# Feed-forward weights loaded later, with the down weights as one transfer and the context in longer rows, in a fused cross-attention and feed-forward kernel

## The chip, the cores and the metric

The kernel runs on one core of a Trainium2 chip. The metric is the device time of one execution in microseconds (us). Lower is better.

## The reference

The input x is 64 sequences of 128 tokens with 512 features, float32; ctx is 64 sequences of 128 tokens with 128 features. Layer norm, grouped cross-attention (16 query heads, 4 key/value groups, head size 32), a projection, then layer norm again and a gated feed-forward with 2048 hidden units whose operands are rounded to 8-bit floats:

```python
x = x + xattn(layernorm(x), ctx_512, ctx_512, Wc, bc)     # softmax(q k^T / sqrt(32)) v, then @ Wc.T + bc
h = layernorm(x)
gate = gelu(_qdot(h, w_gating[0]))                        # _qdot: both operands cast to E4M3, result BF16
x = x + _qdot(gate * _qdot(h, w_gating[1]), w_linear)
```

`w_gating` is 2 x 512 x 2048 float32 (8 MB) and `w_linear` 2048 x 512 float32 (4 MB). Both are cast to 8 bits on their way into SBUF.

## The kernel before

**Tiling and staging.** A sequence s is one tile of 128 tokens. Four sequences are a quad (`R = 4`), and there are 16 quads. Every engine has its program written out by hand, one stream each, and they meet at semaphores. The first part, the fill (`for j in range(STEPS)`, ten steps), takes the first eight sequences through attention, each sequence in stages over several steps: in step j the queries of sequence j are transposed and split in a high and a low part, j-1 has its score maxima taken, j-2 its scores and exponentials, j-3 its values and division, and so on. Then come 16 periods (`for n in PERIODS`), one for each quad. Period n does the feed-forward of quad n and, between its matrix products, the attention of quad n+2 and the projection and second norm of quad n+1.

A period on TensorE has 16 slots m = 0 to 15. In slot m `up` (L638) multiplies the quad's tokens with 128 columns of the gate half and 128 columns of the value half of `w_gating` (lines L651 and L659). The rest of the slot is projection, transposes (L528), score maxima (`scores_for_max`, L567) and so on. Then the `down` products with `w_linear` (L675) follow, between the scores (L588) of quad n+2.

**Weights.** GpSimd (POOL) starts the casting transfers, on its own DMA queue, which the profile calls q0 or software_dynamic. `load_gating(k)` (L332) brings block k of eight, laid out by the host so that each of 128 partitions reads one row of 8 KB and writes 2 KB. Block k serves slots 2k and 2k+1 of every period; only period 0 waits for it. In the fill GpSimd issues one block in each of steps 2 to 9. `load_linear(c)` (L335) brings a quarter of `w_linear` in 512 rows of 2 KB read and 512 B written. Two quarters go out in step 8 and two in step 9. The first `down` waits for all four.

**The other transfers** are issued by SyncE (SP) in one written order, on the queue that the profile calls q1 or hardware_dynamic. For each sequence s: `queries_hi` and `queries_lo` write the transposed queries to scratch memory (L183, L189), `queries_hi_back` waits for the first of these to land and reads it back in a per-head layout (L194), `keys_spread` writes the keys into a block-diagonal tile `kbd` (L214), `load_keys` brings a later sequence's transposed context into `kraw` (L206), and `maxima` places the row maxima (L219). In period n with a = 4(n+2), slot 3 of SP's order has `queries_hi_back(a)` and `keys_spread(a)`, and slot 4 has `load_keys(a+2)`. So a late landing of the queries of a holds the keys of a+2 behind it. SP also loads x (L173) and, once for each quad, the context for the values, `load_ctx` (L176), in rows of 512 B.

**Who waits for kraw.** ScalarE (ACT) copies `kraw` in `keys_hi` (L402). In a period ACT's order has `keys_hi(a+2)` in slot 6 ahead of that slot's gelu (L445), and `up` of slot 8 on TensorE waits for the gelu of slot 6. In slot 7 TensorE has the first `scores_for_max` of sequence a, which waits for `kbd`. VectorE (DVE) forms the product of gate and value (L853).

Of the kernel before, what the change touches and what calls it, by code (L numbers as in the profile page):

```python
# [13 lines left out]
P = 128  # L14
# [2 lines left out]

def build(nc, x, ctx_in, ctx_t_in, wc_t_in, bc, w_gating, w_linear, out):
    NB, S, D = x.shape
    DK = ctx_in.shape[2]  # L20
    HD = 32
    G = DK // HD
    H = D // HD
    J = H // G
    KR = 3 * HD
    SCALE = float(HD) ** -0.5
    HID = w_linear.shape[0]
    KC = D // P
    MC = HID // P
    R = 4  # L30
# [3 lines left out]
    WB = 8  # L34
    EXPS = "natural_log_exp_and_others"
    GELU = "gelu_apprx_tanh_and_others"
    assert (S, D, DK, G, J, KC, MC) == (P, 512, P, 4, 4, 4, 16) and NB % R == 0 and NQ >= 4

# [4 lines left out]
    with es:  # L43
        def sb(name, shape, dt):
            return es.enter_context(nc.sbuf_tensor(name, shape, dt))

        def sem(name):
            return es.enter_context(nc.semaphore(name))


        wg8 = sb("wg8", [P, WB, 2, KC, HID // WB], FP8)
        wl8 = sb("wl8", [P, MC, D], FP8)
# [9 lines left out]
        x_t = [sb(f"x_t{i}", [P, R, D], F32) for i in range(XS)]  # L62
        ctx_t = [sb(f"ctx_t{i}", [P, R, DK], F32) for i in range(2)]
        stats1 = sb("stats1", [P, 6], F32)
# [53 lines left out]
        wl_in = sem("wl_in")  # L118
# [32 lines left out]
        FILL = 2 * R  # L151
        STEPS = FILL + 2
        PERIODS = range(NQ)

        def filled(s):
            return 0 <= s < FILL

        def first_quad(s):
            return 0 <= s < R

        def quad(q):
            return 0 <= q < NQ

        def x_of(s):
            return x_t[s // R % XS][:, s % R, :]

        def x_ready(eng, s):
            eng.wait_ge(x_in[s // R % XS][s % R], 16 * (s // R // XS + 1))

        @block.sync  # L170
        def _(sp):
# [1 line left out]
                sp.dma_start(x_of(s), x[s]).then_inc(x_in[s // R % XS][s % R], 16)  # L173

            def load_ctx(q):
                sp.dma_start(ctx_t[q % 2][:], ctx_in[q * R:(q + 1) * R].rearrange("k p d -> p k d")).then_inc(  # L176
                    ctx_ld[q % 2], 16)

            def queries_hi(s):
# [53 lines left out]
            load_x(3)  # L233
            sp.wait_ge(c_pool, 5)
            load_ctx(0)
            for j in range(STEPS):
                if j < R:
# [23 lines left out]
            for n in PERIODS:  # L261
                a = (n + 2) * R
# [33 lines left out]
        @block.gpsimd  # L296
        def _(pool):
            nc.gpsimd.memset(ident_f[:], 0.0).then_inc(c_pool, 1)
            nc.gpsimd.memset(neg_half[:], -0.5).then_inc(c_pool, 1)
            pool.wait_ge(c_pool, 2)  # L300
            nc.gpsimd.affine_select(out=ident_f[:], in_=ident_f[:], compare_op=ALU.not_equal, fill=1.0,
                                    base=0, pattern=[[-1, P]], channel_multiplier=1).then_inc(c_pool, 1)

            def rstd_first(s):
                i = s % R
                pool.wait_ge(mv1_done, s + 1)
                nc.gpsimd.tensor_scalar(ve1[:, i:i + 1], mv1[:, i, 1:2], EPS, None, ALU.add).then_inc(ve1_done, 1)
                pool.wait_ge(ve1_done, s + 1)
                nc.gpsimd.tensor_tensor(rstd1[:, i:i + 1], ve1[:, i:i + 1], neg_half[:], ALU.pow).then_inc(rstd1_done, 1)

            def rstd_second(s):
                i = s % R
                pool.wait_ge(mv2_done, s + 1)
                nc.gpsimd.tensor_scalar(ve2[:, i:i + 1], mv2[:, i, 1:2], EPS, None, ALU.add).then_inc(ve2_done, 1)  # L314
                pool.wait_ge(ve2_done, s + 1)
                nc.gpsimd.tensor_tensor(rstd2[:, i:i + 1], ve2[:, i:i + 1], neg_half[:], ALU.pow).then_inc(rstd2_done, 1)

            def attn_low(s):
                pool.wait_ge(ahi_done, s + 1)
                if s >= R:  # L320
                    pool.wait_ge(proj_done, s - R + 1)
                nc.gpsimd.tensor_tensor(attn_lo[s % R][:], attn[:], attn_hi[s % R][:].bitcast(F32),  # L322
                                        ALU.subtract).then_inc(alo_done, 1)

            def bias(s):
                if s == 0:
                    pool.wait_ge(bc_in, 16)
                x_ready(pool, s)
                pool.wait_ge(xn_done, s + 1)
                nc.gpsimd.tensor_tensor(x_of(s), x_of(s), bc_rows[:], ALU.add).then_inc(xb_done, 1)  # L330

            def load_gating(k):  # L332
                pool.dma_start(wg8[:, k].rearrange("p a c n -> p (a c n)"), w_gating[k]).then_inc(wg_in[k], 16)

            def load_linear(c):  # L335
                pool.dma_start(wl8[:, 4 * c:4 * c + 4, :],
                               w_linear[512 * c:512 * c + 512, :].rearrange("(m p) d -> p m d", p=P)).then_inc(wl_in, 16)

            for i in range(2):
                nc.gpsimd.memset(kbd[i][:].rearrange("p j g t -> p (j g t)").bitcast(F32), 0.0).then_inc(c_pool, 1)  # L340
            rstd_first(0)
            rstd_first(1)
            for j in range(STEPS):
                if filled(j - 2):
                    load_gating(j - 2)
                if first_quad(j - 4):
                    rstd_second(j - 4)
                if filled(j + 2):
                    rstd_first(j + 2)
                if filled(j - 3) and j - 3 < 6:  # L350
                    attn_low(j - 3)
                if filled(j - 2):
                    bias(j - 2)
                if j == FILL + 1:
                    attn_low(6)
                if j >= FILL:
                    rstd_first(j)
                    load_linear(2 * (j - FILL))
                    load_linear(2 * (j - FILL) + 1)
            for n in PERIODS:  # L360
                a, b = (n + 2) * R, (n + 1) * R
                for m in range(MC):
                    if quad(n + 1) and m == 1:
                        attn_low(b + 3)
                    if quad(n + 2) and m in (3, 6):
                        rstd_first(a + 2 + m // 6)
                    if quad(n + 1) and m in (3, 6, 9, 12):
                        rstd_second(b + m // 3 - 1)
                    if quad(n + 2) and m == 9:
                        bias(a)  # L370
                        bias(a + 1)
                if quad(n + 2):
                    pool.wait_ge(xq8_done, b + R)
                    bias(a + 2)
                    bias(a + 3)
                for i in range(2, R):
                    if quad(n + 2):
                        attn_low(a + i - 2)
                    if quad(n + 3):
                        rstd_first(a + R + i - 2)  # L380
                if quad(n + 2):
                    attn_low(a + 2)
# [137 lines left out]
        def _(pe):  # L520
# [142 lines left out]
            def down(s, part):  # L663
                q, k = s // R, s % R
                if part == 0:
                    if k < 2:
                        pe.wait_ge(gelu_done, MC * (q + 1))
                    else:
                        pe.wait_ge(y_done, s - 1)
                    if s == 0:  # L670
                        pe.wait_ge(wl_in, 16 * 4)
                for m in range(4 * part, 4 * part + 4):
                    if k == 0:
                        pe.wait_ge(act_done, MC * q + m + 1)
                    mm = nc.tensor.matmul(d_bank[k % 2][:], act8[:, m, k * S:(k + 1) * S], wl8[:, m, :],  # L675
                                          start=(m == 0), stop=(m == MC - 1))
                if part == 3:
                    mm.then_inc(down_done, 1)
# [34 lines left out]
            for n in PERIODS:  # L713
                a, b, f = (n + 2) * R, (n + 1) * R, n * R
# [264 lines left out]
```

## Time and profile before

| | us |
|---|---|
| median of 3 runs | 1232.21 |
| lowest and highest of the 3 | 1225.27 and 1232.76 |
| profiled execution, device time | 1229.52 |
| its span in the trace | 1227.7 |

The profile is of one execution. Its span runs from the first to the last recorded event, and 1.8 us of the device time lie around it. Busy shares are of the span: TensorE 96%, VectorE 70%, ScalarE 50%, GpSimd 24%. "PEclk" is TensorE's granted clock as a share of 2.4 GHz, so 0.50 is 1.2 GHz. "DMA share" is the mean busy share of the 16 DMA engines, where packets that overlap count for each, so it can exceed 1. In a timeline, the bracket holds the idle time before an instruction and what ended it.

### The profile page before, as it was taken

The numbers are of one execution on the slowest core, as the hardware profiler recorded it, in microseconds if no ns is written. First come the engines' busy times: TensorE is split into PE (matmuls) and PEld (weight loads), VectorE is DVE, ScalarE is ACT, GpSimd is POOL, SyncE is SP. The second block draws the span as 40 slices with busy tenths as digits, with TensorE's granted clock in tenths as the row PEclk, the third lists the DMA queues.
The fourth block names the chain that finished last, engine by engine and source line by source line (L and its number), as shares of the span: only waits on it lengthen the run. The fifth ranks groups of instructions, "written<-read, shape, count | busy, mean of one in ns | idle before, by whom it ended". The sixth has DMA issues, their size and how long they took to land.

```text
span 1227.7 us, 18526 instructions
## 1 busy us (share of the span) xinstructions
PE 1175.5 (96%) x5875; PEld 586.4 (48%) x5952; DVE 860.5 (70%) x1418; ACT 609.4 (50%) x1058; POOL 290.4 (24%) x405
## 2 busy tenths in 40 slices
PE   2778999999999999999999999999999999999998
PEld 1333545445454544545455454545545454454543
DVE  5777867777676777767777776777777677775532
ACT  1446364564545555454554645555464545545322
POOL 2245222232121222212122222212222122221100
PEclk9878999999999999999999999999999999999999
DMA  8977725445263543526344362535436253450000
GB/s 241 231 175 105 198 83 165 112 127 165 87 175 98 150 128 119 167 76 176 114 147 120 115 186 75 176 92 153 135 100 194 84 167 96 125 160 36 1 35 34
DMA packets 100161, 157.22 MB, mean 128 GB/s; under 512 B 15841, under 2 KB 27105, under 8 KB 99937
## 3 DMA queue, kind: packets, MB, share of 16 engines
q1 hardware_dynamic: 96800, 152.89, 42.5%
q0 software_dynamic: 3264, 3.15, 3.0%
q8 instruction: 48, 0.79, 0.3%
q14 instruction: 49, 0.39, 0.1%
HBM read 97.78 MB, written 50.33 MB: 121 GB/s over the span
## 4 chain that ended last, share of the span: by engine, by line
PE 92%; DMA 2%; DVE 2%; SPq 2%; issue 1%; ACT 1%; POOL 0%; ACTq 0%; DVEq 0%
PE bank L675 18%; PE bank L651 18%; PE bank L659 17%; PE bank L623 14%; PE bank L600 5%; PE bank L588 5%; PE bank L567 5%; PE bank L604 5%; PE bank L528 2%; DMA kraw<-in_ctx_turned 1%; PE bank L635 1%; DMA hi_scratch<-xT_hi 1%; PE bank L575 1%; SPq L206 0%; SPq L214 0%
## 5 line engine op out<-in xcount | busy, mean ns | idle before, releaser
L445 ACT ACTIVATE gate<-bank 128x512 bf16<-128x512 f32 x256 | 152.0, 594 | 236.3 <-PE bank L651 234.9
L651 PE MATMUL bank<-xqT,wg 128*128 128x512 bf16 x990 | 257.1, 381 | 1.8
L659 PE MATMUL bank<-xqT,wg 128*128 128x512 bf16 x981 | 255.9, 379 | 1.5
L803 DVE TENSOR_REDUCE negmax<-bank 128x4 f32<-128x512 f32 x256 | 174.5, 690 | 115.4 <-PE bank L567 115.1
L675 PE MATMUL bank<-wl,act_raw 128*128 128x512 fp8e4 x1024 | 250.7, 381 | 0.0
L853 DVE TENSOR_TENSOR act_raw<-bank,gate 128x512 fp8e4<-128x512 f32 x256 | 174.6, 683 | 36.3 <-PE bank L659 28.6
L411 ACT ACTIVATE probs<-bank 128x512 f32<-128x512 f32 x256 | 139.9, 591 | 117.1 <-PE bank L588 116.5
L659 PEld LDWEIGHTS bank<-xqT,wg 128*128 128x128 fp8e4 x1024 | 99.0, 98 | 122.2 <-DVE act_raw L853 4.7
L322 POOL TENSOR_TENSOR attn_lo<-attn,attn_hi 128x512 fp32r<-128x512 f32 x64 | 81.7, 1277 | 306.3 <-ACT attn_hi L425 306.3
L675 PEld LDWEIGHTS bank<-wl,act_raw 128*128 128x128 fp8e4 x1024 | 86.5, 98 | 121.1 <-issue 37.9
L567 PE MATMUL bank<-kbd,xT_hi 128*128 128x512 f32 x256 | 132.7, 522 | 9.4 <-ACT xqT L438 3.9
L651 PEld LDWEIGHTS bank<-xqT,wg 128*128 128x128 fp8e4 x1024 | 86.0, 98 | 103.8 <-issue 29.0
L588 PE MATMUL bank<-qT,kT 97*128 97x512 f32 x256 | 112.5, 472 | 11.6 <-DMA qT<-negmaxT 7.8
L860 DVE TENSOR_TENSOR out_t<-x_t,y 128x512 f32<-128x512 f32 x64 | 63.5, 993 | 64.9 <-ACT y L451 64.9
L330 POOL TENSOR_TENSOR x_t<-x_t,bc_rows 128x512 f32<-128x512 f32 x64 | 87.4, 1386 | 32.6 <-DVE xq L844 32.6
L314 POOL TENSOR_SCALAR ve<-mv 128x1 f32<-128x1 f32 x64 | 14.3, 223 | 311.6 <-DVE mv L838 311.6
L623 PE MATMUL bank<-wcT_lo,attn_hi 128*128 128x512 f32 x256 | 81.5, 440 | 0.0
L623 PE MATMUL bank<-wcT_hi,attn_lo 128*128 128x512 f32 x256 | 81.3, 439 | 0.0
L623 PE MATMUL bank<-wcT_hi,attn_hi 128*128 128x512 f32 x256 | 80.3, 435 | 0.0
L402 ACT ACTIVATE kT<-kraw 96x512 fp32r<-96x512 f32 x64 | 40.1, 627 | 72.1 <-DMA kraw<-in_ctx_turned 71.9
L588 PEld LDWEIGHTS bank<-qT,kT 97*128 97x128 f32 x256 | 48.7, 192 | 55.7 <-issue 41.3
L816 DVE TENSOR_TENSOR neg_rcp<-bank,rcp 128x512 f32<-128x512 f32 x64 | 44.1, 689 | 43.5 <-ACT rcp L419 43.5
(54 smaller groups left out, 1377.4 us busy)
## 6 DMA issues: line engine op xcount, KB each, us to landing
qT<-hi_scratch SPq DMA_DIRECT2D x128, 256.0 KB, 4.0
x_t<-in_x SPq DMA_DIRECT2D x64, 256.0 KB, 2.9
hi_scratch<-xT_hi SPq DMA_DIRECT2D x64, 256.0 KB, 2.0
lo_scratch<-xT_lo SPq DMA_DIRECT2D x64, 256.0 KB, 2.4
kbd<-kT SPq DMA_DIRECT2D x256, 64.0 KB, 2.9
qT<-lo_scratch SPq DMA_DIRECT2D x64, 256.0 KB, 3.3
out<-out_t SPq DMA_DIRECT2D x64, 256.0 KB, 2.1
kraw<-in_ctx_turned SPq DMA_DIRECT2D x192, 64.0 KB, 2.5
```

The costliest lines, as they stand in the source:

```text
L322: nc.gpsimd.tensor_tensor(attn_lo[s % R][:], attn[:], attn_hi[s % R][:].bitcast(F32), ALU.subtract).then_inc(alo_done, 1)
L330: nc.gpsimd.tensor_tensor(x_of(s), x_of(s), bc_rows[:], ALU.add).then_inc(xb_done, 1)
L411: nc.scalar.activation(probs[:, t % RING, :], s_bank[t % 2][:], ACT.Exp, scale=SCALE).then_inc(exp_done, 1)
L445: nc.scalar.activation(gate[t % 2][:], g_bank[t % 2][:], ACT.Gelu_apprx_tanh).then_inc(gelu_done, 1)
L567: nc.tensor.matmul(b[:], xT_hi[i][:, g * P:(g + 1) * P], kbd[s % 2][:, :, g, :], start=True, stop=True).then_inc(mx_done, 1)
L588: nc.tensor.matmul(s_bank[t % 2][:], kT[i][0:KR + 1, g * S:(g + 1) * S], qT[i][0:KR + 1, :, g, :], start=True, stop=True).then_inc(sc_done, 1)
L623: mm = nc.tensor.matmul(proj_bank[:], u[:, j * S:(j + 1) * S], w[:, j, :], start=(term == 0 and j == 0), stop=(term == 2 and j == J - 1))
L651: mm = nc.tensor.matmul(g_bank[m % 2][:], wg8[:, m // 2, 0, c, m % 2 * P:(m % 2 + 1) * P], xqT[q % 2][:, c, :], start=(c == 0), stop=(c == ...
L659: mm = nc.tensor.matmul(f_bank[m % 2][:], wg8[:, m // 2, 1, c, m % 2 * P:(m % 2 + 1) * P], xqT[q % 2][:, c, :], start=(c == 0), stop=(c == ...
L675: mm = nc.tensor.matmul(d_bank[k % 2][:], act8[:, m, k * S:(k + 1) * S], wl8[:, m, :], start=(m == 0), stop=(m == MC - 1))
L803: nc.vector.tensor_reduce(negmax[s % 2][:].rearrange("p (j g) -> p g j", j=J)[:, g, :], b[:].rearrange("p (j t) -> p j t", j=J), AX.X, ALU ...
L853: nc.vector.tensor_tensor(act8[:, m, :], f_bank[m % 2][:], gate[m % 2][:], ALU.mult, saturate=False).then_inc(act_done, 1)
```

## The change

Three things change, with nothing else in the arithmetic or in the order of any engine but GpSimd.

1. GpSimd issues gating blocks 0 to 3 in steps 6 to 9 of the fill, and blocks 4 to 7 together at the start of period 0. Steps 2 to 5 have none.
2. `w_linear` comes as one transfer, in slot 2 of period 0. The host lays it out so that each partition reads one row of 32 KB and writes 8 KB.
3. The host lays the context out by quads, so that `load_ctx` reads 128 rows of 2 KB in place of 512 rows of 512 B.

```diff
-                sp.dma_start(ctx_t[q % 2][:], ctx_in[q * R:(q + 1) * R].rearrange("k p d -> p k d")).then_inc(
+                sp.dma_start(ctx_t[q % 2][:], ctx_in[q]).then_inc(
...
-            def load_linear(c):
-                pool.dma_start(wl8[:, 4 * c:4 * c + 4, :],
-                               w_linear[512 * c:512 * c + 512, :].rearrange("(m p) d -> p m d", p=P)).then_inc(wl_in, 16)
+            def load_linear():
+                pool.dma_start(wl8[:], w_linear).then_inc(wl_in, 16)
...
-                if filled(j - 2):
-                    load_gating(j - 2)
+                if j >= 6:
+                    load_gating(j - 6)
...
                 if j >= FILL:
                     rstd_first(j)
-                    load_linear(2 * (j - FILL))
-                    load_linear(2 * (j - FILL) + 1)
             for n in PERIODS:
                 a, b = (n + 2) * R, (n + 1) * R
+                if n == 0:
+                    for k in range(STEPS - 6, WB):
+                        load_gating(k)
                 for m in range(MC):
                     if quad(n + 1) and m == 1:
                         attn_low(b + 3)
+                    if n == 0 and m == 2:
+                        load_linear()
...
-                        pe.wait_ge(wl_in, 16 * 4)
+                        pe.wait_ge(wl_in, 16)
...
+        if name == "ctx_512":
+            a = np.ascontiguousarray(a.reshape(b // 4, 4, s, dk).transpose(0, 2, 1, 3))
+        if name == "L0_ffn_w_linear":
+            a = np.ascontiguousarray(a.reshape(-1, 128, a.shape[-1]).transpose(1, 0, 2))
```

On GpSimd, at steps 2 and 3 of the fill before (`wg` is the gating tile `wg8`, L330 adds the projection's bias to x, L307 and L309 make the first norm's factor):

```order
L309 TENSOR_TENSOR rstd<-ve,neg_half 128x1
L333 DMA wg<-in_L_ffn_w_gating 128x2048
L307 TENSOR_SCALAR ve<-mv 128x1
L309 TENSOR_TENSOR rstd<-ve,neg_half 128x1
L330 TENSOR_TENSOR x_t<-x_t,bc_rows 128x512
L333 DMA wg<-in_L_ffn_w_gating 128x2048
```

The same place now:

```order
L309 TENSOR_TENSOR rstd<-ve,neg_half 128x1
L307 TENSOR_SCALAR ve<-mv 128x1
L309 TENSOR_TENSOR rstd<-ve,neg_half 128x1
L330 TENSOR_TENSOR x_t<-x_t,bc_rows 128x512
L307 TENSOR_SCALAR ve<-mv 128x1
```

The two transfers are gone from here, and those of steps 4 and 5 likewise.

On GpSimd, at the end of the fill and the start of period 0 before (`wl` is the tile of `w_linear`, the first attn_lo is that of sequence 6 and the second that of 7):

```order
L333 DMA wg<-in_L_ffn_w_gating 128x2048
L330 TENSOR_TENSOR x_t<-x_t,bc_rows 128x512
L322 TENSOR_TENSOR attn_lo<-attn,attn_hi 128x512
L307 TENSOR_SCALAR ve<-mv 128x1
L309 TENSOR_TENSOR rstd<-ve,neg_half 128x1
L336 DMA wl<-in_L_ffn_w_linear 128x4x512 x2
L322 TENSOR_TENSOR attn_lo<-attn,attn_hi 128x512
```

The same place now:

```order
L333 DMA wg<-in_L_ffn_w_gating 128x2048
L330 TENSOR_TENSOR x_t<-x_t,bc_rows 128x512
L322 TENSOR_TENSOR attn_lo<-attn,attn_hi 128x512
L307 TENSOR_SCALAR ve<-mv 128x1
L309 TENSOR_TENSOR rstd<-ve,neg_half 128x1
L333 DMA wg<-in_L_ffn_w_gating 128x2048 x4
L322 TENSOR_TENSOR attn_lo<-attn,attn_hi 128x512
L336 DMA wl<-in_L_ffn_w_linear 128x8192
```

Four gating blocks stand where the last two quarters of `w_linear` stood, and the whole of `w_linear` comes right behind them, with only one vector operation between.

## Rows read from the trace of the kernel before

**Rows 1.** The page: span, TensorE, DMA share in 40 slices, GpSimd's queue.

```profile
span 1227.7 us, 18526 instructions
...
PE 1175.5 (96%) x5875; PEld 586.4 (48%) x5952; DVE 860.5 (70%) x1418; ACT 609.4 (50%) x1058; POOL 290.4 (24%) x405
...
DMA  8977725445263543526344362535436253450000
...
q0 software_dynamic: 3264, 3.15, 3.0%
```

**Rows 2.** Stretches: busy us (instructions) by engine, PEclk, DMA share, GB/s.

```profile
20.00:30.00 10.00, 2.02 (x3) 0.79 (x3) 3.91 (x6) 1.10 (x2) 1.06 (x2) 1.00 1.02 259
...
45.00:50.00 5.00, 3.72 (x15) 1.73 (x19) 3.96 (x9) 1.23 (x3) 2.78 (x4) 0.50 0.99 243
...
60.00:70.00 10.00, 7.07 (x32) 4.62 (x28) 9.49 (x16) 5.00 (x10) 4.94 (x7) 0.88 0.95 216
...
130.00:140.00 10.00, 9.95 (x52) 5.79 (x50) 6.33 (x13) 4.74 (x10) 1.70 (x4) 1.00 0.85 234
```

**Rows 3.** The chain that ended last, 0 to 165 us: start, us, what.

```profile
24.85 7.88 DMA hi_scratch<-xT_hi
...
35.01 4.23 DMA kraw<-in_ctx_turned
...
65.28 6.03 DMA kraw<-in_ctx_turned
```

**Rows 4.** Timeline of TensorE in the fill and at its end.

```profile
46.28 0.38 PE L575 MATMUL bank<-ident_f,negmax 128*16 128x128 f32 x1 [3.65 <-DVE negmax L803]
...
113.37 0.81 PE L651 MATMUL bank<-xqT,wg 128*128 128x512 bf16 x3
```

**Rows 5.** Timeline of ScalarE in the fill.

```profile
71.33 0.63 ACT L402 ACTIVATE kT<-kraw 96x512 fp32r<-96x512 f32 x1 [0.89 <-DMA kraw<-in_ctx_turned]
```

**Rows 6.** DMA queues, 41 to 43.5 us: packets, MB, share of 16 engines.

```profile
q0 software_dynamic: 97, 0.20, 81.8%
q1 hardware_dynamic: 92, 0.19, 22.1%
```

**Rows 7.** DMA queues, 109 to 128 us.

```profile
q0 software_dynamic: 2252, 1.31, 87.3%
```

**Rows 8.** DMA queues, 122.5 to 125.5 us, all that moved data there.

```profile
q0 software_dynamic: 497, 0.25, 115.0%
q8 instruction: 1, 0.02, 2.0%
```

**Rows 9.** DMA queues, 107.2 to 109.8 us.

```profile
q1 hardware_dynamic: 560, 0.27, 36.0%
```

**Rows 10.** Timeline of GpSimd at the start of period 0.

```profile
116.80 1.61 POOL L336 DMA_DIRECT2D wl<-in_L_ffn_w_linear  x2
120.40 1.27 POOL L322 TENSOR_TENSOR attn_lo<-attn,attn_hi 128x512 fp32r<-128x512 f32 x1 [1.99 <-ACT attn_hi L425]
```

**Rows 11.** Timeline of SyncE's issues in period 0.

```profile
121.81 0.34 SPq L183 DMA_DIRECT2D hi_scratch<-xT_hi  x1
...
128.28 0.81 SPq L194 DMA_DIRECT2D qT<-hi_scratch  x2
...
131.65 1.51 SPq L206 DMA_DIRECT2D kraw<-in_ctx_turned  x3
```

**Rows 12.** DMA issues, 121.75 to 121.9 and 85.1 to 85.3 us: us to landing.

```profile
hi_scratch<-xT_hi SPq DMA_DIRECT2D x1, 256.0 KB, 6.4
...
hi_scratch<-xT_hi SPq DMA_DIRECT2D x1, 256.0 KB, 2.4
```

**Rows 13.** Timelines of ScalarE and TensorE in period 0.

```profile
134.78 0.63 ACT L402 ACTIVATE kT<-kraw 96x512 fp32r<-96x512 f32 x1 [3.18 <-DMA kraw<-in_ctx_turned]
135.32 0.57 ACT L445 ACTIVATE gate<-bank 128x512 bf16<-128x512 f32 x1
...
138.33 1.04 PE L651 MATMUL bank<-xqT,wg 128*128 128x512 bf16 x4
```

More of the change, by code:

```diff
@@ L19, in build @@
     NB, S, D = x.shape
-    DK = ctx_in.shape[2]
+    DK = ctx_in.shape[3]
     HD = 32
@@ L26, in build @@
     SCALE = float(HD) ** -0.5
-    HID = w_linear.shape[0]
+    HID = w_linear.shape[1] * P
     KC = D // P
@@ L971 @@
         if name == "ctx_512":
-            a = np.ascontiguousarray(a.reshape(b, s, dk // 32, 32).transpose(0, 3, 2, 1))
+            a = np.ascontiguousarray(inputs[name].reshape(b, s, dk // 32, 32).transpose(0, 3, 2, 1))
             arrays[f"in_{name}_turned"] = a
```

## The prediction

> **What bounds the kernel now.** I read the page first. TensorE is busy for 1175.5 us of the span of 1227.7 us, and the DMA row is at 7 to 9 tenths only in its first four slices [rows 1]. So the periods are TensorE's, and what a change of transfers can win or lose lies at the start. The fill ends at 113.37 us, with the first gating product [rows 4]. From there TensorE idles almost nowhere, so a stall of TensorE in period 0 adds to the end in full, and so does time won in the fill.
>
> Second, the table of stretches. From 20 to 30 us TensorE is busy for 2.02 us of 10 with a DMA share of 1.02: the transfers bound it there. From 60 to 70 us the share is 0.95, but VectorE is busy for 9.49 us of 10, so two limits run side by side. In period 0, from 130 to 140 us, the share is still 0.85 [rows 2]. That stretch is where the moved weights will land.
>
> Third, the chain of waits. Between 20 and 113 us it holds three DMA pieces: the queries of sequence 2 (7.88 us), the keys of sequence 4 (4.23) and the keys of sequence 7 (6.03) [rows 3]. Everything else in it is compute or SyncE's issuing.
>
> Fourth, the queues apart. Eight gating blocks and four quarters of the down weights took 3.0% of 1227.7 us, or 36.8 us of all 16 engines [rows 1]: 3.07 us for each transfer that reads 1 MB. That is 0.38 us for each of the 8 rows of 8 KB that an engine takes of a block. SyncE's packets of 2 KB took 22.1% of 2.5 us x 16 for 92, or 0.10 us each [rows 6].
>
> **How the two queues share an engine.** This decides the case. With a gating block under way and SyncE's queue full, 97 packets of q0 and 92 of q1 went by in 2.5 us [rows 6]: the turns are by packet, one for one, though one is four times as long. When SyncE's transfer comes later than GpSimd's backlog it fares worse: the queries of sequence 8 were issued at 121.81 us, and from 122.5 to 125.5 only q0 moved data [rows 8, 11]. They landed after 6.4 us, against 2.4 us without q0 [rows 12].
>
> The Trainium skill ("DMA: Bandwidth & Descriptors", section "Queues, rings and completion order") says that an engine takes turns between rows of queues by packet and drains the whole of one, some 9 to 17 descriptors, first. The counts of 97 to 92 agree with turns that don't look at bytes. By that rule the whole share of the new down transfer on one engine could be a single turn; the keys below would land 0.8 us later than in my sum, 8 packets of 0.10 us.
>
> **The fill.** Four blocks leave steps 2 to 5, 4 x 3.07 = 12.3 us of engine time. Block by block:
>
> - Block 0 lies ahead of the queries of sequence 2 and is part of the 7.88 us that they took [rows 3]. From 20 to 30 us everything waits for transfers [rows 2], so the whole block counts: 3.0 us won.
> - Blocks 1 and 2 are in flight between 40 and 57 us. In that stretch the chain has no DMA piece [rows 3]. The keys of sequence 6 would come 3 us earlier, but VectorE, busy for 9.49 us of the ten behind them [rows 2], is the limit. 0 us.
> - Block 3 was issued beside the keys of sequence 7, which took 6.03 us. Without it they land 3 us earlier, but ScalarE had been idle for only 0.89 us when they came [rows 5]: its work before it is late next. 0.9 us.
>
> Sum of the fill: 3.9 us won, between 0 (the backlog refills behind each block) and 12.3 us (every block was on the path). I take 3.9, close to the chain. Steps 6 to 9 issue a block each as before, with other numbers, so nothing changes there. The down weights leave steps 8 and 9, where SyncE has little to move. GpSimd's issues cost about 0.8 us each: two quarters took 1.61 us, with 1.99 us of idleness behind them. Four blocks take 3.2 us from 116.80 and so just fit ahead of attn_lo at 120.40 [rows 10]. Hidden; without that idleness they would cost 1.6 us more than the two quarters.
>
> **Context rows.** One load of 512 packets took most of 36.0% of 2.6 us = 0.94 us of all engines [rows 9]. With 128 packets it is 8 x 0.10 = 0.8. 16 loads save 2 to 3 us of engine time, none on the chain. 0 us, at most 1 gained.
>
> **Period 0.** I keep the times of before; the whole is then 3.9 us earlier.
>
> 1. Blocks 4 to 7 are issued from 116.8 us on and start some 1.4 us later: 4 x 3.07 = 12.3 us of work, with 16 packets per engine of SyncE's two query writes between them (1.6 us). They end near 132.
> 2. The down weights follow at once, issued near 121.7. Before, q0 needed 87.3% of 19 us = 16.6 us for one block and four quarters [rows 7], so 13.5 for the quarters; the longer rows run at the blocks' rate, 12.3 us. An engine has 8 packets of 32 KB read, 1.5 us each. One turn each gives SyncE 8 packets in that time. End near 145.
> 3. The queries of sequence 8 land at about 128 to 129, as before: then they met the quarters, now blocks. SyncE reads them back (16 packets per engine), spreads keys (8) and loads the keys of sequence 10 (6), issued until 133 [rows 11]. That is 30 packets, 8 of which pass before 145. The other 22 need 2.2 us, and the keys land at 147.5 with half a microsecond for completion.
> 4. Before, they were there at 134.78 [rows 13]. Behind them on ScalarE stands the gelu of slot 6, which ended at 135.89, and the product that waits for it began at 138.33: 2.4 us of slack. TensorE's stall is 147.5 - 134.8 - 2.4 = 10.3 us. The kbd tile of slot 7 is due just ahead of that product and lands 1 us ahead of the keys, inside the same stall.
> 5. After an idle time of 3.65 us TensorE's clock was granted at 0.50 (1.2 GHz) for 45 to 50 us [rows 2, 4], and 3.72 us of work cost about twice their time. After 10 us of stall I add 1.5 us, between 0 and 2.
> 6. Gating blocks 4 to 7 are in by 132, with slot 8 at 138; the down weights in by 145, with their first use at 160. Neither is waited for.
>
> Loss in period 0: 11.8 us. No packet of 32 KB is in this trace, so its turn is not shown: the bounds are 0 (short turns) and 15.8 (rival 2).
>
> **Sum.** 1229.5 (profiled execution) - 3.9 + 11.8 = 1237.4, so 1237. The median of the runs is 2.7 us over that execution; I stay with 1237 and let the range hold the difference.
>
> **Rivals.**
>
> 1. *The long rows don't hold the queue* (27%). If an engine cuts a row of 32 KB so that SyncE gets a turn every 0.2 us, as beside the quarters, the 30 packets need 6 us from 132. The keys land at 138.5, 3.7 us late; 1.3 us of stall, no change of the clock. 1229.5 - 3.9 + 1.3 = 1227. This ends not slower. It decides at 137.2 us: keys that land before it cost nothing. For it: the quarters let 2 KB rows by. Against it: blocks of 8 KB rows are turned one for one [rows 6].
> 2. *The queries of sequence 8 wait for the whole backlog* (13%). From 122.5 to 125.5 us they did [rows 8]. Then they land near 144.7, and with the 6.5 us from 128.28 to 134.78 [rows 11, 13] the keys come at 151.2: 14.0 us of stall plus 1.8 of clock, 1229.5 - 3.9 + 15.8 = 1241. Against it: 6.4 us ended it before, and SyncE's packets got turns at 41 us.
> 3. *The fill gives all four blocks back, and period 0 is unhurt* (8%). 1229.5 - 12.3 = 1217. For it: DMA shares of 0.95 to 1.02 until 70 us [rows 2]. Against it: the chain, which has no transfer from 39 to 65 us.
> 4. *The fill gives nothing and period 0 stalls as forecast* (7%): 1241.
>
> Forecast 45%. About 1% of the time (12 us) is what a measurement of this kernel can tell from no change. Over 1% faster, below 1220, needs rival 3: 0.05. Over 1% slower, above 1242 by the profiled execution, is the upper half of rivals 2 and 4: 0.10. Within: 0.85. The range goes from 1222 (rival 1 with a fill worth some more) to 1243. The forecast's own range is 1232 to 1241.
>
> **What would show it.** The queries of sequence 2 land in about 5 us in place of 7.88, and the first gating product starts near 109 in place of 113. In period 0 the keys of sequence 10 take over 10 us to land, ScalarE idles some 15 us for kraw in slot 6, and TensorE idles about 10 us before slot 7 or 8, with a clock of 0.50 behind it. The forecast is wrong if q1 moves more than a packet for each packet of q0 while the down weights pass, or if the first gating product starts 8 us or more earlier.

## The result, and the profile after

The changed kernel takes 1236.99 us (median of 16 runs, 1230.3 to 1239.73) against 1231.2 us (median of 16 runs, 1225.27 to 1233.62). The ratio is 1.0052, with a 95% interval of 1.004 to 1.0064: 0.5% slower. That is less than the 1% that the prediction called a clear difference, but the interval leaves out 1. The profiled execution took 1236.06 us, with a span of 1234.2.

The page, the parts that answer to [rows 1]: span, TensorE, the DMA share in 40 slices, GpSimd's queue.

```profile
span 1234.2 us, 18523 instructions
...
PE 1176.3 (95%) x5875; PEld 587.5 (48%) x5952; DVE 858.5 (70%) x1418; ACT 609.1 (49%) x1058; POOL 287.2 (23%) x402
...
DMA  8776935436263543726355362534436253350000
...
q0 software_dynamic: 1296, 3.15, 2.7%
```

TensorE does the same work within a microsecond, and the span is 6.5 us longer, so the difference is idle time and clock. GpSimd's queue moved the same data in 1296 packets, not 3264, and in 33.3 us of all engines, not 36.8. The transfers themselves became cheaper.

Two of the rows that answer to [rows 4], TensorE's timeline: the turn of the maxima in step 3 (46.28 us before), and the first gating product.

```profile
44.46 0.38 PE L577 MATMUL bank<-ident_f,negmax 128*16 128x128 f32 x1 [3.71 <-DVE negmax L805]
...
110.32 0.81 PE L653 MATMUL bank<-xqT,wg 128*128 128x512 bf16 x3
```

The fill ends 3.05 us earlier (113.37 before). Its chain answers to [rows 3]: the queries of sequence 2 took 6.31 us, not 7.88, and the transfer of 6.03 us for the keys of sequence 7 is gone from it.

```profile
24.91 6.31 DMA hi_scratch<-xT_hi
...
33.51 3.92 DMA kraw<-in_ctx_turned
```

Then period 0, which answers to [rows 13]. ScalarE's timeline first, then TensorE's.

```profile
142.48 0.63 ACT L404 ACTIVATE kT<-kraw 96x512 fp32r<-96x512 f32 x1 [13.94 <-DMA kraw<-in_ctx_turned]
```

```profile
134.59 0.60 PE L530 MATMUL bank<-ident_f,xn 128*128 128x128 f32 x4
141.94 0.80 PE L569 MATMUL bank<-kbd,xT_hi 128*128 128x512 f32 x1 [6.75 <-DMA kbd<-kT]
143.74 1.86 PE L653 MATMUL bank<-xqT,wg 128*128 128x512 bf16 x4 [1.00 <-ACT gate L447]
```

Read them together. In slot 7 TensorE waits 6.75 us for the spread keys of sequence 8, the kbd tile. Then the product of slot 8 waits another 1.00 us for the gelu of slot 6, which stands on ScalarE behind the copy of the keys of sequence 10. Those keys came 32.2 us after the first gating product; before it was 134.78 - 113.37 = 21.4 us. The four matmuls of the product then take 1.86 us where they took 1.04 before. The stretches show the clock beside it (PEclk is the third number from the right):

```profile
130.00:140.00 10.00, 5.14 (x28) 3.13 (x26) 1.86 (x4) 0.00 (x0) 0.91 (x2) 0.99 1.01 155
140.00:145.00 5.00, 2.06 (x5) 0.75 (x6) 1.27 (x2) 2.52 (x5) 0.00 (x0) 0.50 0.90 253
```

From 140 to 145 us, at the end of the idle time and behind it, the clock is granted at 0.50, 1.2 GHz. From the first gating product to the first down product the period takes 166.56 - 110.32 = 56.2 us, against 159.74 - 113.37 = 46.4 before: 9.9 us more, of which 7.75 are the two waits. From the first down product to the last, both kernels need the same within 0.5 us.

SyncE's timeline, answering to [rows 11], shows the hold-up from its side:

```profile
118.75 0.33 SPq L183 DMA_DIRECT2D hi_scratch<-xT_hi  x1
...
126.39 0.81 SPq L194 DMA_DIRECT2D qT<-hi_scratch  x2
127.29 2.42 SPq L214 DMA_DIRECT2D kbd<-kT  x4
129.76 1.50 SPq L206 DMA_DIRECT2D kraw<-in_ctx_turned  x3
```

The keys were issued at 129.76 and needed 11.6 us to land, where 2.0 us were enough before.

### The profile page after: what moved, and what is told of

It is laid out like the page before. It is cut to its first block, busy times and chain, and to the rows that moved or that the text cites. A ratio compares the mean times of both kernels' runs of the same rounds, so it can differ in the third digit from the quotient of the medians.

```text
span 1234.2 us, 18523 instructions
## 1 busy us (share of the span) xinstructions
PE 1176.3 (95%) x5875; PEld 587.5 (48%) x5952; DVE 858.5 (70%) x1418; ACT 609.1 (49%) x1058; POOL 287.2 (23%) x402
## 3 DMA queue, kind: packets, MB, share of 16 engines
q0 software_dynamic: 1296, 3.15, 2.7%
## 4 chain that ended last, share of the span: by engine, by line
PE 91%; DMA 3%; DVE 2%; SPq 1%; issue 1%; ACT 1%; POOL 0%; ACTq 0%; DVEq 0%
PE bank L677 18%; PE bank L653 18%; PE bank L661 17%; PE bank L625 14%; PE bank L602 5%; PE bank L590 5%; PE bank L569 5%; PE bank L606 5%; PE bank L530 2%; DMA hi_scratch<-xT_hi 1%; PE bank L637 1%; DMA kraw<-in_ctx_turned 1%; PE bank L577 1%; DVE negmax L805 0%; SPq L214 0%
## 5 line engine op out<-in xcount | busy, mean ns | idle before, releaser
L569 PE MATMUL bank<-kbd,xT_hi 128*128 128x512 f32 x256 | 132.8, 522 | 14.9 <-DMA kbd<-kT 10.3
L330 POOL TENSOR_TENSOR x_t<-x_t,bc_rows 128x512 f32<-128x512 f32 x64 | 87.5, 1386 | 32.7 <-DVE xq L846 32.6
L569 PEld LDWEIGHTS bank<-kbd,xT_hi 128*128 128x128 f32 x256 | 49.9, 197 | 56.5 <-issue 18.1
```

The costliest lines, as they stand in the source:

```text
L569: nc.tensor.matmul(b[:], xT_hi[i][:, g * P:(g + 1) * P], kbd[s % 2][:, :, g, :], start=True, stop=True).then_inc(mx_done, 1)
```

## The experiments

All eleven are compared with the kernel before on the same chip. "Period 0" below is the time from the first gating product to the first down product in the profiled execution. Unless it is said to be on the kernel before, a version is built on the changed kernel and has its context rows.

### Three lengths of row for the down weights

Rows of 2 KB, with `load_linear(c)` and the host's layout of the kernel before:

```diff
                     if n == 0 and m == 2:
-                        load_linear()
+                        for c in range(4):
+                            load_linear(c)
```

> The changed kernel, but the down weights come in slot 2 of period 0 as the four quarters of before (rows of 2 KB read). Same bytes, same place, same blocks ahead of it. Theory (turns by packet, so the length of the rows holds SyncE's queue): the blocks end near 127 us, then SyncE's 30 packets per engine for the keys of sequence 10 take 0.2 us each, the keys land at 133 to 134 us in place of 142.5, TensorE's stall of 6.75 + 1.00 us shrinks to under 1.5, and the time is 1227 to 1230, some 8 us under the changed kernel. Rival (the amount of data queued behind one another in period 0 does it, whatever its rows): keys at 140 or later, time 1235 to 1238.

Rows of 8 KB:

```diff
-                pool.dma_start(wl8[:], w_linear).then_inc(wl_in, 16)
+                pool.dma_start(wl8[:, 4 * c:4 * c + 4, :], w_linear[:, 4 * c:4 * c + 4, :]).then_inc(wl_in, 16)
```

> The changed kernel, but the down weights come in slot 2 of period 0 as four transfers with rows of 8 KB read (the host's layout of the changed kernel, cut in four along the row). Theory (turns by packet): an engine has 32 packets of 0.38 us for them, SyncE's 30 packets pass one for one at 0.48 us, so the keys of sequence 10 land after 127 + 14 = 141 us, about as late as with rows of 32 KB (142.5); time 1235 to 1237. If the row of 32 KB is bad only because it is one piece that can't be interrupted, this version should be nearly as good as the one with 2 KB rows, 1227 to 1230.

Measured: 2 KB rows 1233.6 us, ratio to before 1.0029 (1.0009 to 1.005), period 0 54.5 us. 8 KB rows 1235.56 us, 1.0043 (1.0026 to 1.006), period 0 56.1 us.

How the queues shared the engines from 131 to 134 us, while the down weights passed (packets, MB, share of 16 engines). The changed kernel, with 32 KB read for each row:

```profile
q0 software_dynamic: 43, 0.35, 109.8%
q1 hardware_dynamic: 46, 0.06, 6.9%
```

The version with 8 KB rows:

```profile
q0 software_dynamic: 136, 0.25, 81.5%
q1 hardware_dynamic: 134, 0.24, 24.0%
```

The version with 2 KB rows:

```profile
q0 software_dynamic: 303, 0.15, 59.7%
q1 hardware_dynamic: 300, 0.54, 54.5%
```

43 to 46, 136 to 134, 303 to 300: turns one for one in packets, whatever a packet holds (the profile counts a row as a packet: 43 of them moved 0.35 MB, 8 KB written for each). That step of the reasoning holds at all three lengths. Its consequence for the time does not. With 2 KB rows I expected a stall under 1.5 us and 1227 to 1230 us; the rival's 1235 to 1238 was not met either. These are TensorE's waits in that version:

```profile
130.58 0.50 PE L571 MATMUL bank<-kbd,xT_hi 128*128 128x512 f32 x1 [0.33 <-DMA kbd<-kT]
132.96 1.02 PE L655 MATMUL bank<-xqT,wg 128*128 128x512 bf16 x4 [1.88 <-ACT gate L449]
138.17 1.17 PE L627 MATMUL bank<-wcT_hi,attn_hi 128*128 128x512 f32 x4 [0.42 <-DVE x_t L834]
146.58 1.04 PE L655 MATMUL bank<-xqT,wg 128*128 128x512 bf16 x4 [3.66 <-ACT gate L449]
```

The first stall went from 7.75 to 2.2 us, as the theory says, and another of 3.66 us came three slots later. ScalarE's timeline names it, the keys of sequence 11:

```profile
131.71 0.63 ACT L406 ACTIVATE kT<-kraw 96x512 fp32r<-96x512 f32 x1 [8.10 <-DMA kraw<-in_ctx_turned]
...
145.41 0.63 ACT L406 ACTIVATE kT<-kraw 96x512 fp32r<-96x512 f32 x1 [9.12 <-DMA kraw<-in_ctx_turned]
```

The data queued in period 0 is the same, so what SyncE gains early it pays later. Of the 9.9 us, some 1.7 hang on the length of the rows in these profiles; by the ratios it would be 2.8 us, but the two intervals overlap. The larger part stays when the rows are short, so it goes with the amount of data.

### One part alone

Only the down weights, on the kernel before (blocks in steps 2 to 9, old context rows):

```diff
                     rstd_first(j)
-                    load_linear(2 * (j - FILL))
-                    load_linear(2 * (j - FILL) + 1)
...
+                    if n == 0 and m == 2:
+                        load_linear()
```

> The kernel before with only the down weights changed: one transfer with rows of 32 KB in slot 2 of period 0; gating blocks in steps 2 to 9 and context rows as before. Theory: no backlog of blocks when the queries of sequence 8 are issued at 121.8 us; their 8 packets pass one for one with the 8 long ones, so they land near 133 us (before 128.2), the keys of sequence 10 near 140 (before 134.8). Stall 140 - 134.8 - 2.4 = 3 us, clock 1 us: time 3 to 5 us over before. Rival (only the blocks of period 0 do it): no difference from before, within 1 us.

Measured: 1235.94 us, ratio 1.0048 (1.0031 to 1.0065), period 0 52.5 us, with waits of 2.41 us for kbd and 1.36 for the gelu behind the keys. So the down weights alone cost 6.1 us of period 0, a microsecond more than expected. The way there was not the one expected: issued at 118.08 us, 0.2 us behind the down weights, the queries of sequence 8 landed after 2.3 us and not near 133. The delay fell on what SyncE issued later: the keys of sequence 10, issued at 124.87, needed 11.1 us.

Only the blocks, on the changed kernel with the quarters back in steps 8 and 9:

```diff
                     rstd_first(j)
+                    load_linear(2 * (j - FILL))
+                    load_linear(2 * (j - FILL) + 1)
...
-                    if n == 0 and m == 2:
-                        load_linear()
```

> The changed kernel, but the down weights as in the kernel before: four quarters with rows of 2 KB, two in step 8 and two in step 9. Blocks 0 to 3 in steps 6 to 9, blocks 4 to 7 at the start of period 0. Theory: the quarters end near 124 us (3 us earlier than before), the four blocks go from there to 138 with SyncE's packets one for one at 0.48 us, the keys of sequence 10 land near 139 where 131.7 would be the time of before; stall about 5 us and 1.5 of clock, less the 3 us of the fill: 2 to 4 us over before. Rival (the long rows alone do it): 3 us under before.

Measured: 1233.94 us, ratio 1.003 (1.0012 to 1.0047), period 0 55.1 us, waits of 4.10 and 1.31 us. Each part alone costs 6.1 and 8.7 us of period 0, both together 9.9: they fill the same gap. Neither rival (only the one, only the other) stands.

Only the context rows, on the kernel before:

```diff
-                sp.dma_start(ctx_t[q % 2][:], ctx_in[q * R:(q + 1) * R].rearrange("k p d -> p k d")).then_inc(
+                sp.dma_start(ctx_t[q % 2][:], ctx_in[q]).then_inc(
```

> The kernel before with only the context in rows of 2 KB. Theory: 16 transfers of a quarter of the packets, none of them on the chain: no difference, ratio within 0.002 of 1; the maxima of step 6 are turned at 82 to 83.5 us as before, period 0 takes 46.3 us. Rival (the context rows give the fill's gain): 3 us under before.

Measured: 1230.37 against 1230.57 us, ratio 0.9993 (0.9976 to 1.0009), maxima of step 6 at 82.72 us, period 0 46.4 us. No difference.

### SyncE's order

```diff
+                        if m == 3:
+                            keys_spread(a)
+                            load_keys(a + 2)
                         if m in (3, 6, 9, 12):
                             queries_lo(a + m // 3 - 1)
                             queries_hi_back(a + m // 3 - 1)
...
-                        if m in (4, 8):
-                            load_keys(a + 1 + m // 4)
-                        if m in (3, 6, 12):
-                            keys_spread(a + {3: 0, 6: 1, 12: 2}[m])
+                        if m == 8:
+                            load_keys(a + 3)
+                        if m in (6, 12):
+                            keys_spread(a + {6: 1, 12: 2}[m])
```

> The changed kernel with SyncE's order altered: in slot 3 of a period the spread of the keys of a and the load of the keys of a+2 are issued ahead of the read-back of the queries of a. Same transfers, same weights. Theory (the first stall is SyncE's keys queued behind the read-back): kbd and the keys of sequence 10 land some 8 us earlier, the stalls of 6.75 and 1.00 us shrink to under 2. But the queries of sequence 9 still lie in the queue until about 141 us, so the keys of sequence 11 come late and a stall of some 4 us takes their place at slot 11: period 0 about 51 to 53 us (changed kernel 56.3, before 46.3), time 3 to 5 us under the changed kernel. If the stall had another cause, no difference from the changed kernel.

In period 0 SyncE now issues the spread keys of sequence 8 and the keys of sequence 10 ahead of the read-back of the queries of 8. Measured: 1234.04 us, ratio 1.003 (1.0014 to 1.0046), period 0 55.0 us. TensorE's waits, then ScalarE's copy of the keys of sequence 10:

```profile
135.30 0.50 PE L572 MATMUL bank<-kbd,xT_hi 128*128 128x512 f32 x1 [0.79 <-DMA kbd<-kT]
140.65 1.87 PE L656 MATMUL bank<-xqT,wg 128*128 128x512 bf16 x4 [4.85 <-ACT gate L450]
```

```profile
139.39 0.63 ACT L407 ACTIVATE kT<-kraw 96x512 fp32r<-96x512 f32 x1 [11.53 <-DMA kraw<-in_ctx_turned]
```

The wait for kbd shrank from 6.75 to 0.79 us, so the spread keys had stood behind the read-back. The keys of sequence 10 were issued at 121.72, but ScalarE got them only at 139.39. Counted from each version's first gating product that is 7.4 us earlier for the issue and 2.4 us for the landing. The queues from 137 to 139 us in this version:

```profile
q1 hardware_dynamic: 394, 0.68, 102.5%
q0 software_dynamic: 5, 0.00, 0.1%
```

So q0 had run dry by 137 us, and ScalarE got the keys 2.4 us behind that, though they had been issued 15 us ahead of it. I had expected period 0 at 51 to 53 us. A better order for SyncE moves the stall from the spread keys to the keys; what comes last of SyncE's transfers still waits until q0's backlog has passed.

### The fill without the cost of period 0

Two blocks to a step in steps 6 to 9, none in period 0, down weights as before:

```diff
-                    load_gating(j - 6)
+                    load_gating(2 * (j - 6))
+                    load_gating(2 * (j - 6) + 1)
```

> Context rows of the change; gating blocks two to a step in steps 6 to 9 (none in steps 2 to 5, none in period 0); down weights as before in steps 8 and 9. It keeps the change of the fill and leaves out that of period 0. Theory: the maxima of step 6 are turned at 79 to 80 us (the kernel before: 82.6), period 0 from its first gating product to its first down product takes 46.3 us plus up to 2, because GpSimd's queue ends some 3 us later than before against the start of the period. Time 1 to 3 us under before. Rival (the fill gives nothing that lasts): within 1 us of before or slower.

Only steps 2 and 5 free:

```diff
-                if j >= 6:
-                    load_gating(j - 6)
+                for k in {3: (0,), 4: (1,), 6: (2, 3), 7: (4, 5), 8: (6,), 9: (7,)}.get(j, ()):
+                    load_gating(k)
```

> Context rows of the change; gating blocks 0 and 1 in steps 3 and 4, 2 and 3 in step 6, 4 and 5 in step 7, 6 in step 8, 7 in step 9; down weights as before. Only steps 2 and 5 are without a block. Theory (only the blocks of steps 2 and 5 lay on the chain): the maxima of step 6 are turned at 79 to 80 us as with none in steps 2 to 5, period 0 takes 46.3 us as before, time 3 to 4 us under before (ratio 0.997). If every block counts, about half of that.

Measured: pairs 1226.42 us, ratio 0.9968 (0.9953 to 0.9983), period 0 46.4 us. Two moved 1225.93 us, ratio 0.9964 (0.9952 to 0.9976), period 0 46.3 us. Both are faster than both kernels: by 4 us against the kernel before, and by 10 to 11 us against the changed one. The first down product of the second version, after a first gating product at 111.05:

```profile
157.40 1.04 PE L675 MATMUL bank<-wl,act_raw 128*128 128x512 fp8e4 x4
```

Freeing steps 3 and 4 as well adds nothing that can be told apart: the blocks there were off the chain. Then one step at a time (down weights as before):

```diff
# only step 2 free
+                for k in {3: (0,), 4: (1,), 5: (2,), 6: (3, 4), 7: (5,), 8: (6,), 9: (7,)}.get(j, ()):
# only step 5 free
+                for k in {2: (0,), 3: (1,), 4: (2,), 6: (3, 4), 7: (5,), 8: (6,), 9: (7,)}.get(j, ()):
```

> Context rows of the change, down weights as before, gating blocks in steps 3, 4 and 5 (one each), two in step 6, one each in 7, 8 and 9: only step 2 is without a block. Theory (the block of step 2 is worth 1.7 to 1.9 us): the maxima of step 2 are turned at 32.5 to 33 us (before 34.4), step 6 takes 15.3 to 15.8 us between its maxima and the last as before; period 0 46.3 us; ratio 0.9985, 2 us under before. If the fill's gain is all step 5's, ratio 1.

> Context rows of the change, down weights as before, gating blocks in steps 2, 3 and 4 (one each), two in step 6, one each in 7, 8 and 9: only step 5 is without a block. Theory: maxima of step 2 at 34.4 to 35.2 us as before, the interval up to the maxima of step 6 13.5 to 14.6 us (before 15.3 to 15.8), worth 1.5 us; period 0 46.3 us; ratio 0.9987. If the fill's gain is all step 2's, ratio 1.

Measured: only step 2 free 0.998 (0.9966 to 0.9995), maxima of step 2 at 33.0 us. Only step 5 free 0.9975 (0.9959 to 0.9991), maxima of step 2 at 34.54, and 14.8 us up to the maxima of step 6 where step 2's version took 15.6. By the ratios each gives its part, 2.5 and 3.1 us, and 4.4 us with both, which agree within their intervals. The two profiles do not show it by the end of the fill: the first gating product starts at 113.13 us with only step 2 free and at 113.65 with only step 5 free, against 113.37 before. In the former the lead of 1.4 us at the maxima of step 2 is down to 0.2 at those of step 6 (82.43 against 82.61); in the latter the interval was expected at 13.5 to 14.6 us and took 14.8. So that each step counts rests on the medians alone. Period 0 took 46.6 and 47.8 us; the latter has a granted clock of 0.50 in its first 2 us, where the kernel before has 1.00.

### The long rows where SyncE has little to do

```diff
                 if j >= FILL:
                     rstd_first(j)
+                if j == FILL:
+                    load_linear()
```

with the blocks as in "only steps 2 and 5 free".

> The blocks in steps 3, 4, 6, 6, 7, 7, 8 and 9 and the context rows of the change, with the down weights as its one transfer of 32 KB rows, but issued in step 8 of the fill. Theory (the long rows cost only where SyncE's chain meets them): they pass between 107 and 121 us, where SyncE has little, and GpSimd's queue ends about when it did before; period 0 takes 46.3 to 48 us, time within 1.5 us of the version with the quarters in steps 8 and 9 (ratio to before 0.996 to 0.998). If long rows are bad wherever they stand, period 0 takes over 50 us.

Measured: 1226.71 us, ratio 0.9961 (0.9945 to 0.9978), period 0 46.6 us. The same transfer with rows of 32 KB costs nothing when it is issued in step 8.

## Why the prediction came out as it did

The forecast was 1237 us, by a fill 3.9 us shorter and a period 0 11.8 us longer. The profile has 3.05 and 9.9, the medians 1236.99. Two misses of one and two microseconds, in opposite directions, cancelled in part. The rest of the closeness is luck with the base: the sum started from the profiled execution, 1229.5 us, where the median of 16 runs is 1231.2. As a difference, 7.9 us were forecast; the profiles have 6.5 and the medians 5.8.

**Turns by packet.** Shown at three row lengths. The rule of the Trainium skill ("DMA: Bandwidth & Descriptors", section "Queues, rings and completion order"), turns between the queues' packets, is borne out in the counts. The form of it that the prediction considered, an engine's whole share of the down transfer as a single turn, is not. From 135 to 137 us of the changed kernel, when only long rows were left on q0:

```profile
q0 software_dynamic: 32, 0.26, 123.6%
q1 hardware_dynamic: 32, 0.07, 9.6%
```

All 16 engines were busy with long rows, and as many packets of q1 passed between them. More than one packet of q1 for each of q0 was to be a sign that the forecast is wrong; the 46 to 43 from 131 to 134 us differ by no more than where that window is cut, as the 32 to 32 here shows. Whether an engine takes one row at a time or drains two or three first, these sums over 16 engines can't tell.

**Block 0, 3.0 us.** Too high by the profiles: the queries of sequence 2 took 6.31 us where about 5 was forecast and 7.88 before, 1.6 us less, and the lead at the maxima of step 2 was 1.7 us, 1.4 with only step 2 free. That version is 2.5 us under before by its ratio, with an interval of 0.6 to 4.2, so the runs don't rule out 3.0. Where the rest of the block's 3.0 us went stays open.

**Blocks 1 and 2, nothing.** Right: freeing them too changed nothing (0.9964 and 0.9968).

**Block 3, 0.9 us.** In the changed kernel's profile the interval up to the maxima of step 6 took 14.6 us and not 15.3, close to the forecast. Over all versions without this block in step 5 it was 0.5 to 1.9 us shorter, and the one with only step 5 free is 3.1 us under before by its ratio, with an interval that begins at 1.1 us. So the term may be too low; how much stays open.

**Context rows and GpSimd's issues, nothing.** Right: 0.9993, and attn_lo still waited for ScalarE, 1.55 us, behind the four blocks. Their issues took 2.24 us, not 3.2.

**The down weights at the blocks' rate, 12.3 us.** This is the term that was mis-sized. It made a turn of 1.5 us for each row of 32 KB. From 131 to 134 us 43 of them took 109.8% of 3 us x 16, which is 1.23 us each, or 9.8 us for an engine's eight. (GpSimd's queue took 2.7% of 1234.2 = 33.3 us in all, which leaves 2.9 us for a block; the 3.07 was a mean of blocks and quarters.) The keys came 10.8 us late, not 12.7. The forecast's own landing time is also a little off: 145, 2.2 and 0.5 add up to 147.7, not 147.5.

**The stall, 10.3 us.** Measured 6.75 + 1.00 = 7.75. The cause, its place in slots 7 and 8, and its order (kbd first, the keys within the same stall) were as forecast. The sum had put all of it down to the keys of sequence 10. Of their 10.8 us of lateness 3.0 were absorbed, where the sum had 2.4.

**The clock, 1.5 us.** Period 0 grew by 9.9 us with 7.75 of waits, which leaves 2.1, not all of which is shown to be the clock.

**The rivals.** The fourth and the third are out by the fill's size: 3.05 us in the profile, 4 us in the versions that keep only the fill's change, neither 0 nor 12.3. The second is out: the queries of sequence 8 landed after 7.6 us, not after the whole backlog. The first is out for this kernel, because a long packet held its turn for 1.2 us, not 0.2. Its price was wrong as well, and mine for it too. With turns of 0.2 us it had 1.3 us of stall; the 2 KB rows, which have those turns, have 6.3 us in the four waits shown, because sequence 11's keys stall next. A sum that follows one sequence's keys to their landing and stops there misses the next ones in the same queue.

## What to carry to other kernels

Two queues on the same DMA engines take turns by packet, so a backlog on one slows the other by the length of its packets, and here shorter ones moved the larger part of the delay to a later transfer. Place bulk loads by what the other queue has to deliver at that time: the same 32 KB rows cost nothing in step 8 and 6 us in slot 2 of period 0. Of several loads that saturate the engines, only those next to a transfer on the chain are worth moving: here two of four.

## What the hardware showed that I had not expected

**A transfer that came second waited before turns began.** The queries of sequence 8 were issued at 118.75 us, and in the changed kernel no packet of q1 moved from 119.5 to 121.7:

```profile
q0 software_dynamic: 126, 0.23, 103.9%
q8 instruction: 1, 0.02, 2.7%
```

Only then the counts go one for one. What the engines had taken on by that time was not measured, so why it waits stays open.

**Profiles of the fill differ by several microseconds, and the granted clock with them.** The version with 2 KB rows for the down weights reached its first gating product at 105.15 us, the one with only steps 2 and 5 free at 111.05, although the former isn't faster by its median. The stretch from 80 to 90 us of the one, then of the other:

```profile
80.00:90.00 10.00, 8.07 (x45) 4.76 (x45) 8.40 (x15) 5.23 (x10) 4.32 (x5) 1.00 0.69 149
```

```profile
80.00:90.00 10.00, 7.92 (x34) 3.47 (x35) 5.82 (x11) 4.26 (x8) 4.83 (x6) 0.66 0.88 175
```

With a granted clock of 1.00 there against 0.66, the step up to the maxima of step 7 takes 10.3 us in the one and 12.8 in the other, and the next 8.4 and 10.1. Of the 13 profiles three have 1.00 in this stretch and 10.3 us for the first of these steps; the other ten have 0.66 to 0.76 and 12.8 to 13.2 us. Which of the two, the clock or the idle time around it, comes first is not shown. Whole executions of the kernel before differ in the same way: the fastest of those beside the last three versions took 1223.85 us with a mean granted clock of 0.992, the slowest 1233.43 with 0.985. So a difference of a few microseconds between single profiles of the fill proves nothing here. That is why the fill's terms above rest on medians and on the steps ahead of 80 us.
